# The second layer's base product as two more slices of seven block products, and gate times silu in one piece

**Trace summary.** How to read it: one execution, slowest core, us unless ns; L and a number is a source line. 1 busy time by engine, 2 the same in 40 slices (tenths; PEclk the granted TensorE clock), 3 DMA queues, 4 the chain that set the end, 5 groups by cost and what they waited for, 6 DMA issues and landing times.

```text
span 2628.2 us, 50628 instructions
## 1 busy us (share of the span) xinstructions
PE 2576.6 (98%) x16172; PEld 2333.7 (89%) x16172; DVE 1908.8 (73%) x3013; ACT 1386.8 (53%) x2563; POOL 322.4 (12%) x388
## 2 busy tenths in 40 slices
PE   6999999999999999999999999999999999999998
PEld 4888888888888899999899999899999889999998
DVE  5788788887888777777777777777777764555565
ACT  3555555555555555555555555555555553434453
POOL 3333333333333000000000000000000000000000
PEclk9999999999999999999999999999999999999999
DMA  6666666666666544444444444444444443444464
GB/s 223 202 236 211 233 217 218 216 220 218 223 223 212 169 154 137 153 145 144 145 156 133 157 141 145 147 156 133 158 140 144 146 144 107 129 131 124 141 181 141
DMA packets 219662, 443.66 MB, mean 169 GB/s; under 512 B 60752, under 2 KB 60880, under 8 KB 219472
## 3 DMA queue, kind: packets, MB, share of 16 engines
q1 hardware_dynamic: 201024, 375.51, 43.9%
q0 software_dynamic: 18432, 67.12, 7.3%
q10 hardware_dynamic: 144, 0.28, 0.0%
HBM read 375.70 MB, written 67.11 MB: 168 GB/s over the span
## 4 chain that ended last, share of the span: by engine, by line
PE 90%; DVE 5%; issue 2%; ACT 1%; DMA 1%; SPq 0%; DVEq 0%; ACTq 0%
PE y_ps L460 9%; PE y_ps L461 9%; PE y_ps L462 9%; PE o_ps L460 6%; PE o_ps L461 6%; PE o_ps L462 6%; PE up_ps L461 6%; PE up_ps L460 6%; PE up_ps L462 6%; PE gate_ps L460 5%; PE gate_ps L462 5%; PE gate_ps L461 5%; PE pair_ps L460 4%; PE pair_ps L461 4%; PE pair_ps L462 4%
## 5 line engine op out<-in xcount | busy, mean ns | idle before, releaser
L913 DVE TENSOR_TENSOR w_lo<-w_raw,w_hi 128x1792 fp32r<-128x1792 f32 (+1 forms) x281 | 516.5, 1838 | 145.9 <-ACT w_hi L640 144.7
L758 ACT ACTIVATE silu<-up,w_bias 128x256 f32<-128x256 f32 x208 | 106.1, 510 | 674.9 <-DVE up L1061 674.9
L640 ACT ACTIVATE w_hi<-w_raw 128x1792 fp32r<-128x1792 f32 (+1 forms) x281 | 428.5, 1525 | 34.4 <-DMA w_bias<-we_dram 34.0
L460 PE MATMUL y_ps<-hid_hi,d_hi 128*128 128x512 f32 (+2 forms) x1120 | 420.0, 375 | 5.7 <-DVE hid_lo L913 5.5
L462 PE MATMUL y_ps<-hid_hi,d_lo 128*128 128x512 f32 (+2 forms) x1120 | 420.5, 375 | 0.0
L461 PE MATMUL y_ps<-hid_lo,d_hi 128*128 128x512 f32 (+2 forms) x1120 | 420.0, 375 | 0.0
L460 PE MATMUL up_ps<-x_hi,w_hi 128*128 128x256 f32 (+2 forms) x1328 | 384.2, 289 | 15.8 <-DVE x_lo L913 12.5
L461 PE MATMUL up_ps<-x_lo,w_hi 128*128 128x256 f32 (+2 forms) x1328 | 385.2, 290 | 0.0
L462 PE MATMUL up_ps<-x_hi,w_lo 128*128 128x256 f32 (+2 forms) x1328 | 385.1, 290 | 0.0
L460 PE MATMUL gate_ps<-x_hi,w_hi 128*128 128x256 f32 (+2 forms) x1120 | 330.7, 295 | 4.8 <-DVE gate L1079 4.5
L462 PE MATMUL gate_ps<-x_hi,w_lo 128*128 128x256 f32 (+2 forms) x1120 | 326.1, 291 | 0.0
(11 more groups left out here) (136 smaller groups left out, 5241.3 us busy)
## 6 DMA issues: line engine op xcount, KB each, us to landing
w_raw<-we_dram SPq DMA_DIRECT2D x433, 256.0 KB, 2.8
w_raw<-sums SPq DMA_DIRECT2D x208, 512.0 KB, 3.5
w_raw<-we_dram SPq DMA_DIRECT2D x208, 384.0 KB, 4.4
x_raw<-xt_dram SPq DMA_DIRECT2D x132, 256.5 KB
made<-we_dram POOLq DMA_DIRECT2D x64, 512.0 KB, 3.8
sums<-made POOLq DMA_DIRECT2D x64, 512.0 KB, 3.9
out<-late SPq DMA_DIRECT2D x128, 256.0 KB, 4.5
w_bias<-we_dram SPq DMA_DIRECT2D x283, 3.0 KB, 4.4
```

The source lines that it names most:

```text
L460: nc.tensor.matmul(ps, left_hi, right_hi, start=start, stop=False, skip_group_check=more)
L640: nc.scalar.activation(out, raw, ACT.Copy).then_inc(done, 1)
L758: nc.scalar.activation(silu[:, j % 2, HALF:N], up2[:, :], ACT.Silu, bias=bias[:, 0:1]).then_inc(silu2_ok, 1)
L913: nc.vector.tensor_tensor(out, raw, hi, ALU.subtract).then_inc(done, 1)
```

**Starting point.**

- median of 3 runs (lowest to highest): 2626.98 us (2625.79 to 2627.84)
- profiled execution: its time, its span: 2630.05 us, 2628.2 us
- PE, weight loads (PEld) busy: 2576.6 us (98%), 2333.7 us (89%)
- DVE (VectorE), ACT (ScalarE), POOL (GpSimd) busy: 1908.8 us (73%), 1386.8 us (53%), 322.4 us (12%)
- chain that ended last: PE, DVE: 90%, 5%
- DMA: 443.66 MB, mean 169 GB/s
- matmuls of line 460 into `pair_ps`: 1040

**Computes.**

```
e   = argmax(cond_8[b])                            # one of 8 experts per batch
up  = x W_up[e]^T + b_up[e]                        # 512 -> 1024
gate= x W_gate[e]^T + b_gate[e]                    # 512 -> 1024
x   = x + (silu(up) * gate) W_down[e]^T + b_down[e]
low = sum_e cond_8[b, e] * ((x As[e]^T) Bs[e]^T)   # rank 16, 8 experts: 128 rows in all
x   = x + x W_base^T + b_base + 2 * low
```

**Change tried.** Whole tiles get ten slices, eight as before and two *layer slices* (at positions 4 and 9). A layer slice makes half of the second layer's 512 outputs for all 512 tokens: seven block products of 6 matmuls of 256 columns for the base, and four low-rank products of 3 matmuls of 256 columns. `lora_a` becomes 24 matmuls of 256 columns. For this, `W_base` and its block sums are split once at the start and kept in DRAM; each layer slice loads them again (high and low, 7 x 256 elements a partition each, in two parts) into the ring that the weights use. VectorE makes four token sums of y per tile, and seven blocks of y are split where four were; the four adds that drained `outputs` go, and three adds of 128x256 and one activation drain each layer slice. The down products are spread anew over the ten slices by `DOWN_FROM`: a slice runs the chunks from its entry up to the next one. Gate x silu of a slice is one multiply of 512 tokens after both halves of silu, and `hid_hi` and `hid_lo` are made for 512 tokens at once. In the smaller tiles `outputs` is by block of features, not by batch, and ScalarE drains it; the output is stored transposed and turned on the host.

```diff
+L_A11, L_S1, L_A12, L_S2, L_S3, L_S4, L_A22 = (QW * k for k in range(7))
+L_EARLY = 4 * QW
+L_ROW = 7 * QW
+SLICES = (0, 1, 2, 3, None, 4, 5, 6, 7, None)
+LAYER_AT = (4, 9)
+NR = len(SLICES)
+DOWN_FROM = (-3, 0, 4, 8, 10, 13, 16, 20, 24, 28, 29)
...
+            def load_layer(k, m):
+                sp.wait_ge(prod1_ok, NR * k + LAYER_AT[m])
+                sp.wait_ge(l_out, 96)
+                slot = LAYER_AT[m] % RING
+                for part, at in enumerate((slice(0, L_EARLY), slice(L_EARLY, L_ROW))):
+                    sp.dma_start(w_hi[:, slot, at].bitcast(F32), layer[m, 0, :, at]).then_inc(lw_in[part], 16)
+                    sp.dma_start(w_lo[:, slot, at].bitcast(F32), layer[m, 1, :, at]).then_inc(lw_in[part], 16)
...
+            def low_rank(ps, at, t_half):
+                w, x = slice(at, at + P), slice(t_half * HALF, (t_half + 1) * HALF)
+                return product(ps[:, 0:HALF], r_hi[:, w], r_lo[:, w], a_hi[:, x], a_lo[:, x], False, True, True)
...
+            def lora_a_blocks(k, first):
+                pe.wait_ge(l_ok, 9)
+                if not first:
+                    pe.wait_ge(a_f_ok, k)
+                for half, parts in enumerate((((R_A, X_B11), (R_A + QW, X_B21)), ((R_AS, X_B22), (R_A, X_T3)))):
+                    for i, (at, q) in enumerate(parts):
+                        pe.wait_ge(y_ok[q], k + 1)
+                        for c in range(2):
+                            w, x = slice(at + c * P, at + (c + 1) * P), slice(c * HALF, (c + 1) * HALF)
+                            ins = product(o_ps[:, half * HALF:(half + 1) * HALF], r_hi[:, w], r_lo[:, w],
+                                          y_hi[:, q, x], y_lo[:, q, x], i == 0 and c == 0, i == 1 and c == 1, True)
+                ins.then_inc(a_ps_ok, 1)
...
-            def whole(k, prev, tail):
+            def whole(k, first, tail):
                 t = k + 1
-                for j in range(NJ):
-                    s, r = NJ * t + j, NJ * k + j
+                def downs(chunks):
+                    for n in chunks:
+                        d_t, at, d = (t, n // DC, n % DC) if n >= 0 else (k, NJ - 1, n + DC)
+                        if d == 0:
+                            down_wait(d_t, at)
+                        down_part(d_t, G, at, d)
+                for i, j in enumerate(SLICES):
+                    r = NR * k + i
+                    chain, other = chain_ps[i % 2], other_ps[i % 2]
+                    lo_n, hi_n = DOWN_FROM[i] - (1 if first and i == 0 else 0), DOWN_FROM[i + 1]
+                    behind = hi_n - 1 if i < NR - 1 else hi_n
+                    if j is None:
+                        m = LAYER_AT.index(i)
+                        def y_there(q):
+                            if m == 0:
+                                pe.wait_ge(y_ok[q], k + 1)
+                        pe.wait_ge(lw_in[0], 32 * (2 * k + m + 1))
+                        pe.wait_ge(gate1_ok, r)
+                        y_there(X_B11)
+                        blocks(chain, i % RING, L_A11, y_hi, y_lo, X_B11, True).then_inc(prod1_ok, 1)
+                        pe.wait_ge(gate2_ok, r)
+                        y_there(X_T1)
+                        blocks(gate_ps, i % RING, L_S1, y_hi, y_lo, X_T1, True)
+                        pe.wait_ge(silu_ok, NJ * t + SLICES[i - 1] + 1)
+                        y_there(X_B21)
+                        blocks(other, i % RING, L_A12, y_hi, y_lo, X_B21, True)
+                        pe.wait_ge(one_ok, r + 1)
+                        y_there(X_T2)
+                        blocks(chain, i % RING, L_S2, y_hi, y_lo, X_T2, False).then_inc(chain6_ok, 1)
+                        pe.wait_ge(a_ok, k + 1)
+                        low_rank(gate_ps, R_B + (m + 2) * P, 1).then_inc(prod5_ok, 1)
+                        low_rank(other, R_B + m * P, 0).then_inc(prod2_ok, 1)
+                        downs(range(lo_n, behind))
+                        pe.wait_ge(half_ok, r + 1)
+                        pe.wait_ge(lw_in[1], 32 * (2 * k + m + 1))
+                        y_there(X_T3)
+                        blocks(chain, i % RING, L_S3, y_hi, y_lo, X_T3, False).then_inc(chain7_ok, 1)
+                        downs(range(behind, hi_n))
+                        pe.wait_ge(five_ok, r + 1)
+                        y_there(X_B22)
+                        blocks(gate_ps, i % RING, L_S4, y_hi, y_lo, X_B22, False)
+                        low_rank(gate_ps, R_BD + m * P, 1).then_inc(lay_gate_ok, 1)
+                        pe.wait_ge(up2_ok, r + 1)
+                        y_there(X_T4)
+                        blocks(chain, i % RING, L_A22, y_hi, y_lo, X_T4, False)
+                        low_rank(chain, R_B + (m + 2) * P, 0).then_inc(lay_ok, 2)
+                        continue
...
+                    if i == LAYER_AT[0] + 1:
+                        pe.wait_ge(o_ok, DC * k + 2)
+                    elif i == 0 and not first:
+                        pe.wait_ge(o_ok, DC * k)
+                    else:
+                        pe.wait_ge(silu_ok, NJ * t + j)
...
-                    if j == 0 and prev is not None:
-                        outputs(prev, G, G - 1, False)
-                    if j == 3:
-                        lora_a(k, G)
-                    if j in MADE_AT:
-                        outputs(k, G, MADE_AT[j], False)
-                    at, d_t = (j - 1, t) if j else (NJ - 1, k)
-                    down_wait(d_t, at)
-                    for d in range(DC - 1):
-                        down_part(d_t, G, at, d)
+                    blocks(chain, i % RING, W_S2, x_hi, x_lo, X_T2, False).then_inc(chain6_ok, 1)
+                    if i == 3:
+                        lora_a_blocks(k, first)
+                    downs(range(lo_n, behind))
                     pe.wait_ge(half_ok, r + 1)
                     x_there(X_T3)
-                    blocks(chain, j, W_S3, X_T3, False).then_inc(chain7_ok, 1)
-                    down_part(d_t, G, at, DC - 1)
+                    blocks(chain, i % RING, W_S3, x_hi, x_lo, X_T3, False).then_inc(chain7_ok, 1)
+                    downs(range(behind, hi_n))
                     pe.wait_ge(five_ok, r + 1)
                     x_there(X_B22)
-                    blocks(gate_ps, j, W_S4, X_B22, False).then_inc(gate_ok, 1)
+                    blocks(gate_ps, i % RING, W_S4, x_hi, x_lo, X_B22, False).then_inc(gate_ok, 1)
                     pe.wait_ge(up2_ok, r + 1)
                     x_there(X_T4)
-                    blocks(chain, j, W_A22, X_T4, False).then_inc(up_ok, 1)
+                    blocks(chain, i % RING, W_A22, x_hi, x_lo, X_T4, False).then_inc(up_ok, 1)
                 if tail:
-                    outputs(k, G, G - 1, False)
-                    down_wait(t, NJ - 1)
-                    for d in range(DC):
-                        down_part(t, G, NJ - 1, d)
+                    downs(range(DOWN_FROM[NR], NJ * DC))
...
-                    dve.wait_ge(silu2_ok, r + 1)
+                    dve.wait_ge(silu_ok, NJ * t + j + 1)
                     dve.wait_ge(gate2_ok, r + 1)
-                    nc.vector.tensor_tensor(gate[:, j % 2, HALF:N], gate[:, j % 2, HALF:N], silu[:, j % 2, HALF:N],
-                                            ALU.mult).then_inc(hid2_f_ok, 1)
-                    dve.wait_ge(silu_ok, s + 1)
-                    dve.wait_ge(gate1_ok, r + 1)
-                    nc.vector.tensor_tensor(gate[:, j % 2, 0:HALF], gate[:, j % 2, 0:HALF], silu[:, j % 2, 0:HALF],
+                    nc.vector.tensor_tensor(gate[:, j % 2, :], gate[:, j % 2, :], silu[:, j % 2, :],
                                             ALU.mult).then_inc(hid_f_ok, 1)
-                if tail:
...
-            def split_hid2(t, j):
-                act.wait_ge(hid2_f_ok, NJ * (t - 1) + j + 1)
-                high(hid_hi[:, j % 2, HALF:N], gate[:, j % 2, HALF:N], hid2_hi_ok)
-            def split_hid1(t, j):
-                act.wait_ge(hid_f_ok, NJ * t + j + 1)
-                high(hid_hi[:, j % 2, 0:HALF], gate[:, j % 2, 0:HALF], hid_hi_ok)
```

More of the change, by code:

```diff
@@ L97, in constants, with build @@
     return {"con_a": a, "con_b": b}
-def build(nc, xt, we, cond, l1, consts_a, consts_b, sums, out):
+def build(nc, xt, we, cond, l1, consts_a, consts_b, sums, layer, a21, out):
     with ExitStack() as ctx:
@@ L212, in run @@
         def run(eng, plan, lead, whole, tile, second_layer):
-            last, count, before, second = plan
+            last, count, before = plan
             lead()
[L218 to L222, removed]
+            whole(0, True, False)
+            with eng.Fori(1, before) as k:
+                whole(k, False, False)
+            whole(before, False, True)
             second_layer(last[G], G)
@@ L380, in tile @@
                     load_plain(here if k < NJ else after, k % NJ)
-                    if back is not None and 3 <= j < 2 + n:
-                        store(back, j - 3, back_b[j - 3])
                 if back is not None:
```

(184 more changed lines are left out.)

422 lines of the change are left out of this document (256 added, 166 removed).

**Forecast.** TensorE was taken to bound the whole tiles, so matmuls removed are time gained: 2627 - 31 (fewer matmuls) + 16 (handover waits) gives about 2612 us. The prediction was 2611 us, range 2597 to 2625.

**Effect.** Slower: a run takes 5.3% more time than it did.

The changed kernel takes 2765.09 us (median; 2760.68 to 2769.47) where the kernel before takes 2626.39 us: 139 us slower, a ratio of 1.0529 with a 95% interval of 1.0506 to 1.0553. The profiled execution spans 2767.6 us.

A forecast was written before the change was run, and what follows sets the result against it.

The forecast's parts named there:

- VectorE's added sums and splits are about balanced by the drains and halves that go: VectorE in whole tiles: the work added by the change about equals the work removed; no time counted for it.
- 3.7 MB per tile of about 78 us, some 47 GB/s to the 146: Layer slices' weight loads, two of 1.84 MB per whole tile: the added DMA rate fits beside the existing 146 GB/s.
- The matmuls that go, 31 us: Second layer of whole tiles: TensorE's matmuls fall from 16.8 to 15.6 us per tile, 31 us gained over 26 tiles.
- The handover of gate x silu, 16 us: Five slices per whole tile: TensorE waits 0.1 to 0.15 us each for the later hid_lo, about 16 us lost.
- The edges I put at 0 to 3 us: Outside the whole tiles: smaller tiles keep their TensorE work, and the edges cost 0 to 3 us.
- The rival forecast: Each of 130 hid handovers costs 0.3 us and layer weights land a little late: 2637 us; chance of slower 0.06.

**Why the prediction was wrong.**

The forecast was 2611 us (2597 to 2625), faster; measured were 2765.09 us against 2626.39 before, 139 us slower.

**Main cause.** Each operand is split: ScalarE makes the high part x_hi, and VectorE from it the low part x_lo. In the last layer slice of each whole tile but the last, VectorE had x_lo of T3 (one of the sums of token blocks) for the next tile ahead of the weights' low part and of the add for which TensorE waits, and ScalarE made x_hi of T3 only after four other activations. VectorE idled 2.76 us, the add came 2 us late, 52.3 us in 25 waits, and behind 14 of them TensorE ran a stretch of matmuls at its lower clock of 1.2 GHz, 0.21 us apart and not 0.12. With x_lo of T3 moved behind the adds that drain the slice, and nothing else changed, the kernel took 2690.61 us, 74.5 of the 139 us less: TensorE was idle for 49 us less, and its same matmuls took 26 us less. With VectorE's order kept and ScalarE's x_hi of T3 put first it took 2701.95 us, so it is the wait between the two lists and not the amount of VectorE's work.

**"VectorE's added sums and splits are about balanced by the drains and halves that go": the step that failed.** The totals are balanced (1908.8 us before, 1912.9 after), but the sum of an engine's work says nothing on when one add of it ends. A normal slice runs up to 12 matmuls of the down product, some 2.8 us, between its fourth product and the last; the last layer slice has 3 of them and three low-rank products of 3 short matmuls there. TensorE comes to the last product at 6.4 us from the slice's start, and the chain through both lists needed 8.5 us. I had worked out the handover of `hid_lo` to 0.05 us and had not walked the lists of the new slices at all.

**"3.7 MB per tile of about 78 us, some 47 GB/s to the 146", "which fits": wrong.** The average fits, the moment doesn't. The early part, 1 MB, can be asked for only one slice ahead, some 7 us before it is used, and its two transfers took 5.4 and 6.7 us to land, next to the weights' own. In the first 1000 us, with GpSimd's transfers on the same engines (0.69 of the DMA time), TensorE waited up to 2.7 us for them, at times with slow matmuls behind the wait. Leaving the layer slices' loads out gave 36 us (2728.95 us), and 27.6 us once the first cause was mended (2662.96 against 2690.61 us).

**The matmuls that go, 31 us: right in count, and not seen in the time.** A tile has 468 matmuls of 256 columns and 96 of 512, 77.8 us by 0.118 and 0.233 us each; before it was 336 and 168, 78.95 us, and that is just what the tile took. With the first cause mended and the loads left out it takes 79.6 us. Some 1.9 us of small delays have come in and eat the 1.2 us: about 0.9 us in the third slice, where the weights' own load comes late, 0.4 in the handovers of `hid_lo`, 0.25 in the layer slices, the rest in smaller ones. What of it could be had back wasn't tried.

**The handover of gate x silu, 16 us: mechanism right, size too large.** The one piece makes `hid_lo` end just when it is needed. But by the trace each of the five handovers of a tile lost 0.07 to 0.08 us, not 0.1 to 0.15: 9 to 10 us in all. With x_lo of T3 behind the drains, going back to two halves gave nothing in the time (2694.43 against 2690.61 us), as TensorE then waited longer for the layer's weights.

**"The edges I put at 0 to 3 us": too small.** Storing 4.1 MB of split weights at the start delayed the first tile that works by block products by 9.2 us, and the plain weights came 4.5 us late behind the last whole tile. With x_lo of T3 behind the drains and every transfer of the layer's weights left out, neither wait is there and the kernel took 2649.01 us: 14 us for the edges, and still 21 us over the kernel before that ran beside it.

**The rival forecast**, 2637 us out of late handovers and a little late loading, named two things that exist, but the largest cause was not in it. Nor was the clock in it, nor anywhere in the sum: by it 74.5 us came back where 52.3 us of waits went.

So of the 139 us: 74.5 T3's place with the clock behind it, 27.6 the layer slices' loads, 14 the edges' transfers, and some 22 small delays beyond what the fewer matmuls save. The first three are differences of measured times, in this order of mending; the last is what is left.

**What to carry to other kernels.**

When a stage of a full TensorE gets a new kind of slice, don't add up each engine's work: write down for that slice the order of every engine's list, mark what each instruction waits for on another engine, and compare the end of the one add that TensorE needs with the time at which it comes there. Work for a later slice goes behind the instruction that frees an accumulator, never ahead of it, above all if it waits for another engine. And count a transfer by the time between the moment at which its buffer comes free and the moment of use, not by the mean rate.

**What the runs showed of the hardware.**

Waits of 2 to 3 us in a kernel that otherwise keeps TensorE full were followed at times by a stretch at the lower clock: matmuls of 256 columns 0.21 us apart and not 0.12, mostly 16 or 17 of them, 1.5 us lost. With one such wait per tile, behind 1000 us, it came after 5 of 15 waits; in the first 1000 us, where most tiles also had one of over 1 us for the layer's weights, 13 times in ten tiles. Not every such wait did it: with T3 behind the drains the waits for the layer's weights were up to 3.1 us long, and two stretches followed. With the waits for the add gone the granted clock was 0.995 in the mean of the profiled execution, and 0.984 with them. The Trainium skill ("TensorE: Matmul & The Clock Gate", "What's actually happening") puts it that the throttled state is the default and activity releases it; the trace agrees in the direction, with these numbers.

While GpSimd adds, VectorE's subtractions of 128x512 take about 1.2 us where they take 0.68 us elsewhere. The changed kernel at its start, where 4.1 MB of stores run as well:

```profile
97.20 0.68 DVE L1110 TENSOR_TENSOR d_lo<-w_raw,d_hi 128x512 fp32r<-128x512 f32 x1
97.80 1.21 DVE L1110 TENSOR_TENSOR x_lo<-x_raw,x_hi 128x512 fp32r<-128x512 f32 x1
```

The kernel before, which has no such stores, shows it too, so that they aren't needed for it:

```profile
90.90 0.68 DVE L913 TENSOR_TENSOR d_lo<-w_raw,d_hi 128x512 fp32r<-128x512 f32 x1
91.50 1.23 DVE L913 TENSOR_TENSOR x_lo<-x_raw,x_hi 128x512 fp32r<-128x512 f32 x1
92.26 1.07 POOL L418 TENSOR_TENSOR made<-made 128x256 f32<-128x256 f32 x1
```

Over the whole trace of the kernel before, none of the 497 subtractions of this form that no GpSimd instruction overlaps took over 0.8 us, and 40 of the 43 that GpSimd covers over nine tenths of their length did.
